# A graph network kernel: scaling on ScalarE in the pass into the last layer, attention products of staged chunks on TensorE

## What was changed

In the pass, VectorE now computes only statistics of a chunk, and from the root a scale and an offset for each row; ScalarE computes relu(scale * x + offset) with one instruction for each of the 14 columns and issues the store, and VectorE adds the rows to X. ScalarE takes the root of the next chunk before it scales the present one. For staged chunks of the first attention step a second load brings the same rows to another buffer (`own`), TensorE transposes them, ScalarE copies the transposes to SBUF, TensorE multiplies by the attention vectors, and VectorE copies the two products of each row out of PSUM. ScalarE copies the transposes of a chunk before it stores the chunk ahead of it.

```diff
+        attnT = sb("attnT", [P, 2])
+        scales = sb("scales", [P, 2, 2, CH])
...
+            for h in (0, 1):
+                for k in (0, 1):
+                    sp.dma_start(attnT[h * D:(h + 1) * D, k:k + 1],
+                                 attn_w[:, k * D:(k + 1) * D].rearrange("o f -> f o")).then_inc(loaded, 16)
...
                     load_staged("d", 2 * i + s, s)
+                    sp.dma_start(own[:, s, :, :], staged_rows("d", 2 * i + s)).then_inc(staged_loaded[s], 16)
...
+            def seat_pass(k, rows):
+                r_to = [Reached(act, f"act_pass_{k}{s}", FIRST) for s in (0, 1)]
+                def scaled_rows(c, s):
+                    act.wait_ge(seats_stored[k][s], r_to[s].reg)
+                    r_to[s].skip(16)
+                    act.wait_ge(scales_ready, r_scales.more(1))
+                    part = X[:, ds(c * CH, CH), :]
+                    for j in range(CH):
+                        last = nc.scalar.activation(rows[s][:, j, :], part[:, j, :], ACT.Relu,
+                                                    bias=scales[:, s, 1, j:j + 1], scale=scales[:, s, 0, j:j + 1])
+                    last.then_inc(scaled, 1)
+                    act.wait_ge(scaled, r_scaled.more(1))
+                    act.dma_start(seat_rows(k, c), rows[s][:, :, :]).then_inc(seats_stored[k][s], 16)
+                root(CH)
+                with act.Fori(0, NCH // 2 - 1) as i:
+                    for s in (0, 1):
+                        root(CH)
+                        scaled_rows(2 * i + s, s)
+                root(CH)
+                scaled_rows(NCH - 2, 0)
+                scaled_rows(NCH - 1, 1)
+                root(2)
...
+            def raw_chunk(table, c, s, then=None):
+                for _ in PIECES[s]:
+                    exps()
+                if then is not None:
+                    turn_copy(CH, TR_OF[then])
+                store_raw(seats(table, 0, c), s, AW)
+            def step_end():
+                act.wait_ge(dif_ready, r_dif.more(1))
+                nc.scalar.activation(ET[0:AW, :, :], DT[0:AW, :, :], ACT.Exp).then_inc(exp_ready, 1)
+                act.wait_ge(dif_ready, r_dif.more(1))
+                nc.scalar.activation(fm[:, 6:8], fm[:, 4:6], ACT.Exp).then_inc(exp_ready, 1)
+            def step_d(table, k):
                 wide_to = act.value_load(WI[0:1, ds(k, 1)], min_val=0, max_val=COLS)
                 with act.Fori(0, NCH // 2) as i:
                     with act.If(i * (2 * CH) < wide_to):
                         for s in (0, 1):
-                            for _ in PIECES[s]:
-                                exps()
-                            store_raw(seats(table, first, 2 * i + s), s, AW)
-                act.wait_ge(dif_ready, r_dif.more(1))
-                nc.scalar.activation(ET[0:AW, :, :], DT[0:AW, :, :], ACT.Exp).then_inc(exp_ready, 1)
-                act.wait_ge(dif_ready, r_dif.more(1))
-                nc.scalar.activation(fm[:, 6:8], fm[:, 4:6], ACT.Exp).then_inc(exp_ready, 1)
-            with act.Fori(0, K2 // 2) as n:
-                step_d(alt_d, 0, 2 * n + 1)
-                step_d(even_d, 0, 2 * n + 2)
-            with act.Fori(0, NCH // 2) as i:
+                            raw_chunk(table, 2 * i + s, s)
+                step_end()
+            with act.Fori(0, SPLIT // 2) as i:
                 for s in (0, 1):
-                    root(CH)
-                    store_rows(seat_rows("e", 2 * i + s), row_be[s][:, :, :], seats_stored["e"][s])
-            root(2)
+                    raw_chunk(alt_d, 2 * i + s, s)
+            turn_copy(CH, TR_OF[0])
+            with act.Fori(SPLIT // 2, NCH // 2 - 1) as i:
+                for s in (0, 1):
+                    raw_chunk(alt_d, 2 * i + s, s, 1 - s)
+            raw_chunk(alt_d, NCH - 2, 0, 1)
+            raw_chunk(alt_d, NCH - 1, 1)
+            step_end()
+            with act.Fori(1, K2 // 2) as n:
+                step_d(even_d, 2 * n)
+                step_d(alt_d, 2 * n + 1)
+            step_d(even_d, K2)
+            seat_pass("e", row_be)
...
+            r_staged = [Reached(pe, f"pe_staged{s}", 16 * 3 * (K3 // 2)) for s in (0, 1)]
+            with pe.Fori(0, K3 // 2):
+                for s in (0, 1):
+                    pe.wait_ge(staged_loaded[s], r_staged[s].more(32))
+                    pe.sem_inc(pe_waited, 1)
+                    turn(own[:, s, :, :], CH, TR_OF[s])
+                    for r in range(CH):
+                        h = r % 2
+                        last = nc.tensor.matmul(HP[:, 2 * s + h, r // 2 * 2:r // 2 * 2 + 2], hT[h * D:(h + 1) * D, r // 2, :],
+                                                attnT[h * D:(h + 1) * D, :], start=True, stop=True)
+                    last.then_inc(conv_ready, 1)
...
-            def norm(xr, to, R):
-                m_sum, m_dif, m2, var, sd, rs = (lnw[:, k, 0:R] for k in range(6))
+            def spread_of(xr, R):
+                m_sum, m_dif, m2, var = (lnw[:, k, 0:R] for k in range(4))
                 for r in range(R):
                     last = v.bn_stats(st[:, r, :], xr[:, r, :])
                 last.then_inc(dve_step, 1)
...
                 v.scalar_tensor_tensor(var, m_dif, D / 4.0, m2, ALU.mult, ALU.add).then_inc(dve_step, 1)
                 dve.wait_ge(dve_step, nth())
                 dve.sem_inc(var_ready, 1)
+            def norm(xr, to, R):
+                m_sum, sd, rs = (lnw[:, k, 0:R] for k in (0, 4, 5))
+                spread_of(xr, R)
...
-                                rows_here(s, late)
+                                dve.wait_ge(staged_loaded[s], r_staged[s].more(32))
...
-                        dots(g[:, j0:j1, :], n)
+                        if not late:
+                            dots(g[:, j0:j1, :], n)
+                        elif j0 == 0:
+                            dve.wait_ge(conv_ready, r_conv.more(1))
+                            two = HP[:, 2 * s:2 * s + 2, 0:CH].rearrange("p h (q k) -> p q h k", k=2)
+                            v.tensor_copy(g[:, :, D:D + 2].rearrange("p (q h) k -> p q h k", h=2), two).then_inc(dve_step, 1)
+                            dve.wait_ge(dve_step, nth())
...
-            with dve.Fori(0, NCH // 2) as i:
+            r_scaled = Reached(dve, "dve_scaled")
+            def scales_of(c, s, by=None):
+                sc, off = scales[:, s, 0, :], scales[:, s, 1, :]
+                dve.wait_ge(sd_ready, r_sd.more(1))
+                v.reciprocal(sc, lnw[:, 4, :]).then_inc(dve_step, 1)
+                dve.wait_ge(dve_step, nth())
+                if by is not None:
+                    v.tensor_tensor(sc, sc, by, ALU.mult).then_inc(dve_step, 1)
+                    dve.wait_ge(dve_step, nth())
+                v.scalar_tensor_tensor(off, lnw[:, 0, :], -0.5, sc, ALU.mult, ALU.mult).then_inc(dve_step, 1)
+                dve.wait_ge(dve_step, nth())
+                dve.sem_inc(scales_ready, 1)
+            def add_rows(c, s):
+                dve.wait_ge(scaled, r_scaled.more(1))
+                part = xcols(c)
+                v.scalar_tensor_tensor(part, row_be[s][:, :, :], mixb[:, 0:1], part, ALU.mult, ALU.add).then_inc(dve_step, 1)
+                dve.wait_ge(dve_step, nth())
+            def rows_of_e(c, s, before=None):
+                spread_of(xcols(c), CH)
+                scales_of(c, s)
+                if before is not None:
+                    add_rows(before, 1 - s)
+            fresh()
+            rows_of_e(0, 0)
+            with dve.Fori(0, NCH // 2 - 1) as i:
                 fresh()
-                for s in (0, 1):
-                    dve.wait_ge(seats_stored["e"][s], r_seats["e"][s].reg)
-                    r_seats["e"][s].skip(16)
-                    stage_e(row_be[s][:, :, :], xcols(2 * i + s), CH, rows_ready)
-            dve.wait_ge(seats_stored["e"][1], r_seats["e"][1].reg)
+                rows_of_e(2 * i + 1, 1, 2 * i)
+                rows_of_e(2 * i + 2, 0, 2 * i + 1)
+            rows_of_e(NCH - 1, 1, NCH - 2)
+            add_rows(NCH - 1, 1)
+            for s in (0, 1):
+                dve.wait_ge(seats_stored["e"][s], FIRST + 16 * NCH // 2)
```

More of the change, by code:

```diff
@@ L288, in _build @@
         var_ready = sem("var_ready")
+        scales_ready = sem("scales_ready")
+        scaled = sem("scaled")
         sd_ready = sem("sd_ready")
@@ L1110, in _ @@
             act.wait_ge(seats_cleared, 64)
+            r_scales, r_scaled = Reached(act, "act_scales"), Reached(act, "act_scaled")
+            def seat_pass(k, rows):
[20 more added lines that the diff above has]
+                root(2)
             with act.Fori(0, NCH // 2) as i:
@@ L1155, in _ @@
             root(2)
-            def step_d(table, first, k):
+            def raw_chunk(table, c, s, then=None):
[10 more added lines that the diff above has]
+            def step_d(table, k):
                 wide_to = act.value_load(WI[0:1, ds(k, 1)], min_val=0, max_val=COLS)
@@ L1245, in _ @@
             pe.wait_ge(iotas, 1)
-            pe.wait_ge(loaded, 16 * 20)
```

(7 more changed lines are left out.)

## The computation

```python
h = jnp.maximum(_layernorm(x, axis=-1), 0.0)          # x is 100000 x 64
x = x + _L2_gnn_ref(h, attn_w, temp, src, dst)        # 8 attention steps
h = jnp.maximum(_layernorm(x, axis=-1), 0.0)
x = x + _L3_gnn_ref(h, src, dst)                      # 10 propagation steps
...
# _L2: th = h * temp[0]; then in each step
s1 = h @ w_src
s2 = h @ w_dst
e = jax.nn.leaky_relu(s1[src] + s2[dst])
a = _edge_softmax(e, dst, n)
h = jax.ops.segment_sum(h[src] * a[:, None], dst, num_segments=n)
th = th + h * temp[k + 1]
...
# _L3: out = w[0] * feat; then in each step
m = (h * src_norm[:, None])[src]
h = jax.ops.segment_sum(m, dst, num_segments=n) * dst_norm[:, None]
out = out + w[step + 1] * h
```

## The kernel as it stood

| | before |
|---|---|
| time, median of 3 runs (lowest, highest) | 9520.51 us (9502.75, 9526.55) |
| time of the profiled execution | 9467.41 us |
| its span | 9465.4 us |
| VectorE busy | 5618.4 us (59%) |
| GpSimd busy | 5716.2 us (60%) |
| ScalarE busy | 593.2 us |
| TensorE busy, matmul | 1655.0 us (17%), granted clock 0.515 in the mean |
| first attention step: dot products first and last begin | 5576.3 and 6130.9 us |
| its staged chunks, 5960 to 6150 us | VectorE busy 160.16 us, GpSimd 2.01 us, TensorE 1.33 us |
| the pass: first and last add of a chunk in rowsB (14 of the 28) | 7289.4 and 7474.4 us |
| the pass, 7285 to 7490 us | VectorE busy 175.40 us, ScalarE 25.60 us, GpSimd 1.00 us |

### Profiler output for the unedited kernel

How to read it: one execution, slowest core, us unless ns; L and a number is a source line. 1 busy time by engine, 2 the same in 40 slices (tenths; PEclk the granted TensorE clock), 3 DMA queues, 4 the chain that set the end, 5 groups by cost and what they waited for, 6 DMA issues and landing times.

```text
span 9465.4 us, 62268 instructions
## 1 busy us (share of the span) xinstructions
PE 1655.0 (17%) x7434; PEld 1182.1 (12%) x7434; DVE 5618.4 (59%) x18903; ACT 593.2 (6%) x1241; POOL 5716.2 (60%) x5754
## 2 busy tenths in 40 slices
PE   4444334211244301441002200000000000000000
PEld 1113233211233201331002200000000000000000
DVE  4347677658777754335668878855556755444520
ACT  0001111100111100110000000000000000000000
POOL 5757747646677574665757237076653276777767
PEclk7565555555555555555555555555555555555555
DMA  6003333210344522383333421124323122433210
GB/s 230 0 13 82 82 83 82 65 29 19 78 108 109 106 81 68 83 265 88 93 110 105 109 53 45 45 43 40 39 36 56 54 47 57 44 43 39 34 26 19
DMA packets 1192433, 664.53 MB, mean 70 GB/s; under 512 B 1049995, under 2 KB 1063232, under 8 KB 1189796
## 3 DMA queue, kind: packets, MB, share of 16 engines
q10 hardware_dynamic: 880608, 373.78, 14.4%
q0 software_dynamic: 174560, 154.63, 11.6%
q1 hardware_dynamic: 137188, 135.45, 4.8%
HBM read 236.69 MB, written 430.16 MB: 70 GB/s over the span
## 4 chain that ended last, share of the span: by engine, by line
DVE 35%; issue 23%; POOL 21%; another core or an unknown queue 6%; PE 3%; DMA 3%; DVEq 1%; POOLq 1%; ACT 1%; ACTq 0%
POOL G L564 13%; DVE G L2030 5%; DVE st L1523 4%; POOL look L564 4%; POOL out L568 3%; DVE xm L1536 2%; DVE wide_block L1540 2%; DVE X L1796 1%; PE TR L1236 1%; PE TR L1226 1%; DVE X L1793 1%; DVE xm L1549 1%; DVE agg L1617 1%; PE HP L1218 1%
## 5 line engine op out<-in xcount | busy, mean ns | idle before, releaser
L564 POOL DMA_INDIRECT G<-tab,idxs x1260 | 1340.6, 1064 | 453.7 <-issue 412.3
L564 POOL DMA_INDIRECT look<-flagtab,idxs x588 | 632.1, 1075 | 206.4 <-issue 176.1
L564 POOL DMA_INDIRECT X<-in_x,dst_gat x392 | 426.3, 1088 | 180.5 <-issue 120.3
L564 POOL DMA_INDIRECT G<-alt_e,idxs x420 | 440.2, 1048 | 151.9 <-issue 143.6
L1226 PE MATMUL TR<-w4T,shared 128*128 128x64 f32 x2356 | 486.7, 400 | 240.7 <-ACT shared L987 177.8
L1226 PEld LDWEIGHTS TR<-w4T,shared 128*128 128x128 f32 x2356 | 473.3, 311 | 333.6 <-issue 333.6
L564 POOL DMA_INDIRECT pair<-lookup,idxs x392 | 420.9, 1074 | 139.7 <-issue 122.5
L564 POOL DMA_INDIRECT G<-alt_d,idxs x392 | 402.8, 1028 | 138.8 <-issue 125.9
L568 POOL DMA_INDIRECT seatmap<-vals,idxs x392 | 396.3, 1011 | 140.8 <-issue 126.0
L1523 DVE BATCH_NORM_STATS2 st<-xin 128x6 f32<-128x64 f32 x3136 | 421.2, 216 | 60.8 <-DVE wide_block L1540 24.1
L1243 PE MATMUL HP<-ident,tcar 128*64 128x128 f32 (+1 forms) x21 | 8.7, 415 | 2420.0 <-DVEq L1448 1842.9
(11 more groups left out here) (517 smaller groups left out, 7099.8 us busy)
## 6 DMA issues: line engine op xcount, KB each, us to landing
tab<-wide_block ACTq DMA_DIRECT2D x294, 448.0 KB, 2.5
tab<-rowsB ACTq DMA_DIRECT2D x98, 448.0 KB, 2.5
xin<-tab SPq DMA_DIRECT2D x84, 448.0 KB
raw<-G ACTq DMA_DIRECT2D x84, 448.0 KB
xin<-in_x SPq DMA_DIRECT2D x56, 448.0 KB
tab<-wide_block ACTq DMA_DIRECT2D x2, 12544.0 KB
out<-shared ACTq DMA_DIRECT2D x56, 448.0 KB
staged<-wide_block SPq DMA_DIRECT2D x20, 1120.0 KB
```

Of the source, the lines that this page charges most:

```text
L564: pool.indirect_dma_start(to, None, table, bass.IndirectOffsetOnAxis(ap=index, axis=0), bounds_check=bound, oob_is_err=False).then_inc(s, 16)
```

## Measured

Change in run time: +0.82%.

| | before | after |
|---|---|---|
| time, median of 34 runs (lowest, highest) | 9516.51 us (9368.77, 9617.74) | 9543.33 us (9441.06, 9643.82) |
| ratio of the comparison, 95% interval | | 1.0082 (1.0054 to 1.0110) |
| the profiled execution, its time and its span | 9467.41 and 9465.4 us | 9547.78 and 9545.9 us |
| VectorE, ScalarE, TensorE (matmul) busy | 5618.4, 593.2, 1655.0 us | 5509.7, 692.0, 1710.2 us |

The kernel became slower. How much is less sure than that: the comparison leaves out runs more than 1.5% above the fastest run of the same kernel, which cuts at 9509 us before and at 9583 us after. The medians of all 34 runs differ by only 26.8 us, 0.28%, their means by 0.40%.

A forecast was written before the change was run, and what follows sets the result against it. The prediction took VectorE to set the pace in both changed stretches. It counted 34 us saved in the attention step and 25 us lost in the pass, about 9 us faster, and forecast 9511 us, range 9470 to 9545.

The forecast's parts named there:

- The order of the pass: Pass into the last layer: ScalarE roots chunk c+1 before scaling chunk c, and VectorE waits for those rows; little overlap.
- The price of an instruction: Pass: fourteen ScalarE instructions in a row, estimated 0.22 us apart for 64 elements with scale and bias, 3.1 us.
- the prediction's own form: Pass: fourteen instructions plus 0.1 us of signals replace 2.29 us from root to add; 0.9 us more a chunk, 28 chunks.
- The sum: Whole kernel: 34 us saved in the attention step and 25 us lost in the pass, about 9 us faster.
- The way to the other side: Pass loses 56 us at 0.30 us apart, attention gains only 22 us, kernel near 9555 us; slower by over 0.3%: 0.13.
- The attention part: First attention step: ten staged chunks lose VectorE dot products, 43 us in all; 34 us counted as loads may not keep up.

## Review

### Why the prediction was wrong

**The main cause.** VectorE now waits, in each of the 28 chunks of the pass into the last layer, until ScalarE has scaled fourteen columns in fourteen instructions, 4.74 us in a row. The pass takes 276.6 us in place of 211.9, so it alone costs 65 us. With only the pass changed, the kernel took 1.0090 times as long as before (1.0056 to 1.0125). With only the attention part changed it took 0.9947 times as long (0.9910 to 0.9985). The product is 1.0037, near the 0.28% between the medians of the changed kernel and the one before. The ratio measured for the change itself is 1.0082 (1.0054 to 1.0110), above that product.

**The order of the pass: right.** The prediction said that ScalarE takes the root of chunk c+1 before it scales chunk c, so that VectorE, which adds c before the statistics of c+2, waits the scaling out. The trace shows just that: root to 7357.55, scaling from 7357.45 to 7362.19, add at 7362.36, the next statistics at 7363.69. With chunk c scaled before the root of chunk c+1 is taken, and nothing else changed, the stage took 193.2 us at the same 4.75 us of scaling, since the scaling then lies beside the statistics.

**The price of an instruction: the step that failed.** The prediction replaced the 2.29 us from the end of the root to the add by fourteen ScalarE instructions, and its term for them was "I estimate 0.22 us apart for 64 elements with scale and bias, 3.1 us". Measured is 0.332 us apart and 4.74 us. It set beside each other one root of 0.31 us and VectorE's statistics, which stand 0.13 us apart at 0.22 us each; none of its rows showed ScalarE instructions of this kind in a row. The trace of the kernel before did hold a price of elements on ScalarE: with a bias, 679 ns on 512 elements and 580 ns on 384, 0.77 ns for each, so that the root's 0.31 us alone would have pointed to 0.35 us for 64 elements before any overlap. The fourteen overlap by 0.424 - 0.332 = 0.092 us only, and a second operand read for each partition is dear: with the scale a constant, one instruction took 332 ns in place of 424. The root that served as the yardstick, 0.31 us, has one such operand and 14 elements. With the terms that the runs showed, the sum can be made from it: 0.31 us, plus 50 elements at 0.84 ns, plus a second operand at 0.092 us, less the overlap of 0.092 us, gives 0.35 us, within 6% of the measured 0.332.

The Trainium skill has these terms, in "ScalarE: Activation LUTs", section "What ACT_TABLE_LOAD costs": an ACTIVATE with immediate scale and bias at 186 ns and 0.833 ns for each element, about 93 ns for each pointer operand, and about 93 ns of overlap back to back. An estimate from this page of the Trainium skill makes one instruction 186 + 53 + 186 = 425 ns and the spacing 332 ns; the traces agree, with 424 and 332 ns, and with 332 and 240 ns when the scale is a constant.

With 0.332 in place of 0.22 the prediction's own form gives 4.74 + 0.1 - 2.29 = 2.55 us a chunk and 71 us over 28; the stage shows 64.7 us. The form is a little high because the root-to-add stretch grew by 2.5 and 2.4 us in turn (to 4.81 and 4.68 us) and the time from an add to the next statistics fell by 0.1 us. So 25 us in the sum should have read 65 to 71 us. The 7.39 us that the prediction gave as the cycle before is also the longer of two that alternate: the statistics began at 7298.25, 7305.09 and 7312.48, and the mean cycle was 7.1 us before and 9.5 us after. The sum did not use it.

**The way to the other side.** The prediction named it, with 0.30 us apart and 56 us of loss, and gave slower by over 0.3% a chance of 0.13. With 71 in place of 25 us its own sum reads 34 saved and 71 lost, 37 us slower.

**The attention part: right in mechanism, low in size.** The prediction counted 43 us saved from the durations of the dot products that leave VectorE and took 9 us off, in case loads and copies hold the chunks at 15 to 17 us. They did not: a chunk takes 14.6 us, and VectorE waits for TensorE's products only once, 1.7 us ahead of the first of the ten chunks. From chunk 18 to the end of the step it was 203.3 us and is 157.0 us, 46.3 us less, and each of the two values came again within 0.6 us in every other profile taken of the kernels with or without this part. The step as a whole is only 32.0 us shorter in the two first profiles, because the gathered chunks before it took 386.3 us against 372.0; they took 374.5 us with only the attention part changed and 380.0 us in the kernel before profiled again, so that is spread from run to run and not the change.

**The sum.** By stages the change costs 64.7 us in the pass and gives back 46.3 us in the staged chunks: +18 us, 0.2%. The forecast was -9 us. The measured median lies 27 us above the one before, and inside the forecast's 9470 to 9545 us by less than two microseconds; that it lies inside owes more to the width of the range than to the sum, whose sign was wrong. What was measured beyond the +18 us is not explained by any run. One rival stands: an earlier sweep, in which the change edits nothing, took 683 to 709 us in five profiles with the attention part and 664 to 683 us in three without it, so the attention part may cost some 20 us there, or this is chance.

### What to carry to other kernels

Before work moves from one wide VectorE instruction to many small ones on ScalarE, price one of them by its terms (fixed part, each operand that is read for each partition, elements) and multiply by the count: here 64 elements were 54 of 424 ns. Then write down the order of the two engines side by side: work that is handed over helps only if it lies beside something that the giver still has to do. Two lines in another order made the difference between a stage 65 us longer and one 19 us shorter.

### What the runs showed of the hardware

- A ScalarE instruction on 128x64 fp32 from SBUF takes 424 ns with scale and bias read for each partition, 332 ns with the scale a constant; in a row they stand 332 and 240 ns apart. VectorE's statistics on the same rows last 216 ns and stand about 128 ns apart (14 in 1.88 us), so the overlap of one engine says little of another's.
- Over 896 elements the same instruction takes 1.12 us: fourteen times the elements for 2.6 times the time.
- Fixed addresses do not make these instructions faster: 14 in 4.73 and 4.75 us outside the loop, 14 in 4.74 us inside.
- A strided load of 448 KB joined by a second one of the same rows: the two were issued at 6050.29 and 6050.75 us, and the transposes could begin at 6056.42, so the pair landed within about 6 us. The loads and stores of this DRAM table took 7.3 us in the median before the change and 7.0 us after it, with ten more loads.
